# A quarter of the gates in each of the two attention phases of a graph network

### What is the reference?

```python
# x [12500,256], src/dst [200000] (dst sorted), edge_attr_64 [200000,64]; E = 200000 edges
h = relu(layernorm(x))
for W, al, ar in ((W1, al1, ar1), (W2, al2, ar2)):       # two attention layers, 4 heads of 64
    feat = (h @ W).reshape(N, 4, 64)
    e = leaky_relu(sum(feat*al)[src] + sum(feat*ar)[dst], 0.2)
    ex = exp(e - segment_max(e, dst)[dst])
    a = ex / segment_sum(ex, dst)[dst]
    h = elu(segment_sum(feat[src] * a, dst) (+ h in the second layer))
x = x + h
h = relu(layernorm(x))                                    # message layer
gate = sigmoid(silu(edge_attr_64 @ V1 + b1) @ V2 + b2)    # depends on the attributes alone
aggr = segment_sum(gate * h[src], dst)
x = x + h + silu(concat(h, aggr) @ U1 + c1) @ U2 + c2
```

### Which lines change?

- The copy of the attributes is issued in the first phase of the program (`pad_edges`), in eight shares and a rest, from ScalarE's queue, and no longer in the first attention phase.
- Both attention phases make and store a quarter of the gates: the first those of visits 0 to 3 of each iteration, the second those of visits 8 to 11. The message phase reads both back and makes those of visits 4 to 7 and 12 to 15.
- In the attention phases the gates that are turned, multiplied and put through the silu in iteration i belong to iteration i+1; their tanh runs at the start of iteration i+1. The places of the steps between the visits move.
- In the message phase, the first gate matmul stands behind both pairs of sums of a group of four visits, not between them; the next tables are loaded after the weighing of the third group, not of the first. Both tanhs stand ahead of the silus.

```diff
+EARLY = (0, 2)
+LATER = (1, 3)
...
-        self.share = e // self.NI // 16 * 16
+        self.COPIES = 8
+        self.share = e // self.COPIES // 16 * 16
...
 def pad_edges(...):            @block.scalar
             act.dma_start(M.attr[E:EB * P, :], M.zeros[:, :]).then_inc(M.attr_up, 16)
+            for n in range(S.COPIES):
+                share = slice(n * S.share, n * S.share + S.share)
+                act.dma_start(M.attr[share, :].rearrange("(a b) f -> a (b f)", a=16),
+                              attr[share, :].rearrange("(a b) f -> a (b f)", a=16)).then_inc(M.attr_up, 16)
...
 def attend(...):               # `if gates is not None` goes everywhere
-                sp.load(blocks, block_r[:, bass.ds(i * U, QUAD)])
+                sp.load(blocks, block_r[:, bass.ds(i * U + EARLY[layer - 1] * QUAD, QUAD)])
...
-                        sp.wait_ge(gates_up, 2 * i + 4)
-                        sp.dma_start(M.gates[bass.ds(i * P, P), :], ...
-                    if attr is not None:
-                        share = bass.ds(i * S.share, S.share)
-                        sp.dma_start(M.attr[share, :]..., attr[share, :]...).then_inc(M.attr_up, 16)
+                    sp.wait_ge(gates_up, 2 * i + 2)
+                    sp.dma_start(M.gates[layer - 1][bass.ds(i * P, P), :], ...
...                             @block.tensor
+            gate_turn(0, 0, 0)
+            gate_first(0)
+            for c in range(2):
+                gate_second(0, c)
...
-                            if u == 0:
-                                gate_turn(i, p, j)
-                            if u == 3:
-                                gate_first(i)
-                            if u in (8, 10):
-                                gate_second(i, (u - 8) // 2)
+                        if u == 3:
+                            gate_turn(i + 1, 1 - p, j + p)
+                        if u == 9:
+                            gate_first(i + 1)
+                        if u in (12, 14):
+                            gate_second(i + 1, (u - 12) // 2)
...                             @block.scalar
-                            if u == 6:
-                                silus(i)
-                            if u >= OWN - 2:
-                                tanh(i, p, j, u - (OWN - 2))
+                        if u == 1:
+                            for c in range(2):
+                                tanh(i, p, j, c)
                         if u == OWN - 1:
+                            silus(i + 1)
                             weights(i + 1, 1 - p)
...                             @block.vector
-                        if gates is not None and u == 1:
-                            gate_copy(i)
+                        if u == 7:
+                            gate_copy(i + 1)
...
 def pass_messages(...):
-    OWN = U // Q - 1
+    OWN = len(LATER)
...
-        rbf = sb("rbf", [P, 2, U - Q, NR])
-        early = sb("early", [P, 2, Q, F])
+        rbf = sb("rbf", [P, 2, OWN * Q, NR])
+        early = sb("early", [P, 2, len(EARLY), Q, F])
...                             @block.sync, tables(i, p)
-                sp.dma_start(early[:, p, :, :]..., M.gates[bass.ds(i * P, P), :]).then_inc(tables_up[p], 16)
+                for n in range(len(EARLY)):
+                    sp.dma_start(early[:, p, n, :, :]..., M.gates[n][bass.ds(i * P, P), :])\
+                        .then_inc(tables_up[p], 16)
...
-                    sp.wait_ge(weighed, i * (2 * U // Q) + 2)
+                    sp.wait_ge(weighed, i * (2 * U // Q) + 2 * EARLY[-1] + 2)
...                             @block.tensor
                         sums(q, p, s, 0)
-                        if n2:
-                            first(n2.number)
                         if n1:
                             second(n1.number, 1, n1.slot)
                         sums(q, p, s, 1)
+                        if n2:
+                            first(n2.number)
...                             @block.scalar
-            def quad(n, slot, last):
-                gates(n, 0)
-                if last:
-                    gates(n, 1)
+            def quad(n, slot):
+                for c in range(2):
+                    gates(n, c)
                 silus(n + 1, 1 - slot)
-                if not last:
-                    gates(n, 1)
...
 build:
-        pad_edges(nc, S, K, M, src, dst)
+        pad_edges(nc, S, K, M, src, dst, attr)
-        attend(nc, S, K, M, er3, acc, 1, attr)
         sort_attributes(nc, S, K, M, attr)
+        attend(nc, S, K, M, er3, acc, 1, (V1, b1, V2, b2))
-        attend(nc, S, K, M, er3, acc, 2, gates=(V1, b1, V2, b2))
+        attend(nc, S, K, M, er3, acc, 2, (V1, b1, V2, b2))
```

More of the change, by code:

```diff
@@ L156, in _, with pad_edges @@
             link.run(dve.memset(K.eps[:, :], EPS))
-def pad_edges(nc, S, K, M, src, dst):
+def pad_edges(nc, S, K, M, src, dst, attr):
     EB, E = S.EB, S.E
@@ L852, in _, with attend @@
             link.run(dve.tensor_tensor(er3[:, :, 2, :], rest[:, :, :], er3[:, :, 1, :], ALU.subtract))
-def attend(nc, S, K, M, er3, acc, layer, attr=None, gates=None):
+def attend(nc, S, K, M, er3, acc, layer, gates):
     NI = S.NI
@@ L913, in attend @@
         passed_pe, passed_pool = sem("passed_pe"), sem("passed_pool")
[L914 to L934, removed]
+        rbf = sb("rbf", [P, 2, QUAD, NR])
+        rbfT = sb("rbfT", [P, 2 * P])
+        hidden = sb("hidden", [P, 2, QUAD * P])
+        gate = sb("gate", [P, 2, QUAD, F])
+        V1 = sb("V1", [P, F])
+        V2 = sb("V2", [P, 2, F])
+        b1 = sb("b1", [P, 2])
+        b2 = sb("b2", [3, F])
+        b2_3 = sb("b2_3", [3, F], BF16)
+        b2_wide = sb("b2_wide", [P, F], BF16)
+        ones_wide = sb("ones_wide", [P, P], BF16)
+        part = sb("part", [3, F], BF16)
+        rest = hot[0:3, 0, 0:4, :].rearrange("p (a b) c -> p a (b c)", a=2)
+        psH = ps("psH", [P, 2, 512])
+        (gate_weights_up, gate_turned, gate_rbfT_up, gate_hidden_in, gate_hidden_up, gate_in, gates_up, bias_linked,
+         passed_gate) = (sem(n) for n in (
+             "gate_weights_up", "gate_turned", "gate_rbfT_up", "gate_hidden_in", "gate_hidden_up", "gate_in", "gates_up",
+             "bias_linked", "passed_gate"))
+        rbf_up = [sem(f"rbf_up{p}") for p in range(2)]
+        gate_stored = [sem(f"gate_stored{p}") for p in range(2)]
         CREDIT = BANKS
@@ L970, in _ @@
             tables(1, 1)
[L971 to L983, removed]
+            V1_d, b1_d, V2_d, b2_d = gates
+            blocks = [sp.alloc_register(f"sp{layer}_block{v}") for v in range(QUAD)]
+            for n in range(2):
+                sp.dma_start(V1[n * NR:n * NR + NR, :], V1_d).then_inc(gate_weights_up, 16)
+            sp.dma_start(V2[:, :, :], V2_d.rearrange("(k p) f -> p k f", p=P)).then_inc(gate_weights_up, 16)
+            sp.dma_start(b1[:, :].unsqueeze(2), b1_d.rearrange("(k p o) -> p k o", p=P, o=1), allow_slow_non_contiguous=True)\
+                .then_inc(gate_weights_up, 16)
+            sp.dma_start(b2[:, :], b2_d.rearrange("(o f) -> o f", o=1).broadcast_to([3, F])).then_inc(gate_weights_up, 16)
+            sp.wait_ge(tiles_up, 32)
+            sp.wait_ge(M.attr_up, S.attr_copies * 16)
+            attributes(0, 0)
+            attributes(1, 1)
             with sp.Fori(0, NI // 2) as j:
@@ L991, in _ @@
                     tables(i + 2, p)
-                    if gates is not None:
-                        sp.wait_ge(gate_turned, i + 1)
-                        attributes(i + 2, p)
-                        sp.wait_ge(gates_up, 2 * i + 4)
-                        sp.dma_start(M.gates[bass.ds(i * P, P), :], gate[:, p, :, :].rearrange("p v f -> p (v f)"))\
-                            .then_inc(gate_stored[p], 16)
-                    if attr is not None:
-                        share = bass.ds(i * S.share, S.share)
[L1000 to L1003, removed]
+                    sp.wait_ge(gate_turned, i + 1)
+                    attributes(i + 2, p)
+                    sp.wait_ge(gates_up, 2 * i + 2)
+                    sp.dma_start(M.gates[layer - 1][bass.ds(i * P, P), :], gate[:, p, :, :].rearrange("p v f -> p (v f)"))\
+                        .then_inc(gate_stored[p], 16)
             sp.wait_ge(tiles_up, 32)
             for p in range(2):
[L1006 to L1010, removed]
+                sp.dma_start(M.gates[layer - 1][(NI + p) * P:(NI + p + 1) * P, :], gate[:, p, :, :].rearrange("p v f -> p (v f)"))\
+                    .then_inc(gate_stored[p], 16)
+                sp.wait_ge(rbf_up[p], (NI // 2 + 1) * 16 * QUAD)
+                sp.wait_ge(gate_stored[p], (NI // 2 + 2) * 16)
                 sp.wait_ge(tables_up[p], (NI // 2 + 1) * 16 * TABLES)
@@ L1074, in gate_turn @@
                 hold(pe, rbf_up[p], j * (16 * QUAD) + 16 * QUAD, passed_gate)
-                pe.wait_ge(gates_up, 2 * i + 2)
+                if not (isinstance(i, int) and i == 0):
+                    pe.wait_ge(gates_up, 2 * i)
                 for k in range(2):
```

(54 more changed lines are left out.)

8 lines of the change are left out of this document (4 added, 4 removed).

### What did one profiled run look like?

The page is one execution under the profiler, slowest core; times in us unless marked ns, Lnnn a source line. Parts: engine busy times, 40 slices in busy tenths (PEclk is TensorE's granted clock), DMA queues, the critical chain, the costliest instruction groups (busy, mean ns, idle before and its releaser), DMA issues. The chain is left out here.

```text
span 8635.0 us, 165030 instructions
## 1 busy us (share of the span) xinstructions
PE 6635.2 (77%) x31396; PEld 4652.1 (54%) x31397; DVE 5864.4 (68%) x17070; ACT 4302.4 (50%) x13957; POOL 5352.8 (62%) x5301
## 2 busy tenths in 40 slices
PE   0547877778786568888888886069999999999989
PEld 0334444444443445555555554057777777777778
DVE  4357777778786577777777777856666666666633
ACT  0335555555554257778877776523333333333322
POOL 1057777777776177777777776156666666666621
PEclk9767676766667878889888898589999999999999
DMA  3335555555554345555555555644444444444433
GB/s 60 93 105 152 151 154 152 149 151 157 152 152 131 117 134 152 155 153 155 156 154 153 155 156 157 193 123 123 120 123 123 121 122 123 122 121 123 123 109 110
DMA packets 783659, 1173.34 MB, mean 136 GB/s; under 512 B 455521, under 2 KB 545042, under 8 KB 781924
## 3 DMA queue, kind: packets, MB, share of 16 engines
q0 software_dynamic: 266736, 753.44, 31.2%
q1 hardware_dynamic: 516804, 419.48, 16.6%
q10 hardware_dynamic: 80, 0.02, 0.0%
HBM read 1032.44 MB, written 192.74 MB: 142 GB/s over the span
## 5 line engine op out<-in xcount | busy, mean ns | idle before, releaser
L1022 POOL DMA_INDIRECT attend_G<-table,attend_index x3392 | 3411.5, 1006 | 1186.9 <-issue 874.6
L1071 PE MATMUL attend_psP<-attend_G,attend_hot 128*128 128x260 f32 x6656 | 2614.0, 513 | 347.7 <-DVE all_acc L1278 116.9
L1164 ACT ACTIVATE attend_G<-attend_G 128x64 f32<-128x64 f32 x9984 | 2427.2, 336 | 6.8
L1565 POOL DMA_INDIRECT messages_G<-h,messages_index x1696 | 1786.8, 1054 | 853.6 <-PE messages_psP L1619 434.3
L1071 PEld LDWEIGHTS attend_psP<-attend_G,attend_hot 128*128 128x128 f32 x6656 | 1383.3, 239 | 968.7 <-DVE all_acc L1278 416.7
L1278 DVE TENSOR_TENSOR all_acc<-all_acc,attend_psP 128x260 f32 x3120 | 1308.5, 419 | 181.0 <-PE attend_psP L1071 69.2
L1611 PE MATMUL messages_psG<-messages_W,messages_hidden 128*128 128x256 f32 x4992 | 1252.3, 380 | 0.0
L1611 PEld LDWEIGHTS messages_psG<-messages_W,messages_hidden 128*128 128x128 f32 x4992 | 855.4, 191 | 163.8 <-issue 0.3
L1656 ACT ACTIVATE messages_gate<-messages_psG 128x512 f32<-128x512 f32 x624 | 372.6, 597 | 1057.3 <-PE messages_psG L1611 1055.1
L1619 PE MATMUL messages_psP<-messages_G,messages_hot 128*128 128x256 f32 x3328 | 866.2, 383 | 0.0
L1721 DVE TENSOR_TENSOR all_acc<-all_acc,messages_psP 128x256 f32 x1664 | 695.9, 418 | 247.5 <-DVE messages_G L1703 85.7
(11 more groups left out here) (244 smaller groups left out, 7875.1 us busy)
## 6 DMA issues: line engine op xcount, KB each, us to landing
attend_local_b<-local_row SPq DMA_DIRECT2D x212, 512.0 KB
attend_G<-table,attend_index POOLq DMA_INDIRECT x3392
gates<-attend_gate SPq DMA_DIRECT2D x106, 512.0 KB
messages_early<-gates SPq DMA_DIRECT2D x106, 512.0 KB
attr<-in_edge_attr_dram SPq DMA_DIRECT2D x104, 480.0 KB
messages_rbf<-attr SPq DMA_DIRECT2D x1272, 32.0 KB
messages_G<-h,messages_index POOLq DMA_INDIRECT x1696
table<-project_row POOLq DMA_DIRECT2D x48, 520.0 KB, 3.4
```

Source lines behind the costliest of these rows:

```text
L1022: pool.indirect_dma_start(G[:, p, u, :], None, M.table, bass.IndirectOffsetOnAxis(index[:, p, u:u + 1], 0))\
L1071: pe.matmul(psP[:, u % BANKS, 0:ROW], hot[:, p, u, :], G[:, p, u, :], start=True, stop=True).then_inc(summed, 1)
L1164: ins = act.activation(row, row, ACT.Copy, scale=G[:, p, u, h * HW + D:h * HW + HW])
L1565: pool.indirect_dma_start(G[:, p, u, :], None, M.h3, bass.IndirectOffsetOnAxis(index[:, p, u:u + 1], 0))\
```

### What were the times without the change?

| | us |
|---|---|
| median of 3 runs | 8646.88 (8644.71 to 8648.25) |
| the profiled execution | 8637.02, span 8635.0 |

### Faster or slower?

The edit cost 11.3% of the run time.

| | before | after |
|---|---|---|
| median, us | 8646.28 (8644.71 to 8648.25, 4 runs) | 9627.6 (9584.51 to 9641.1, 4 runs) |
| ratio | | 1.1126 (95% interval 1.1091 to 1.1161) |
| profiled execution's span, us | 8635.0 | 9639.4 |

The change makes the kernel 11% slower. Busy time by stretch in the kernel after, one row from inside each of its three edge phases (first attention, second attention, messages); the columns are those of the earlier trace rows: stretch and length, busy us and instructions of TensorE, its weight loads, VectorE, ScalarE and GpSimd, granted clock, DMA share, GB/s.

The account below looks back on a forecast made before the run. The message phase was taken as bound by TensorE, with GpSimd the next floor, and the attention phases by the gathers. Message -260, first attention +60, second -10, copy +20: -190, so 8455 us, range 8320 to 8580.

Parts of the forecast that it names:

- the attention phases are bound by the gathers: Attention phases: gathers set the pace, 21.0 us an iteration without gates and 21.7 with; the first becomes like the second.
- +60: First attention phase: now making gates, it takes 0.6 us more in each of 104 iterations, some 60 us.
- the longer chain may give 10 us back: Second attention phase: drawing the gate steps out over a longer chain may save 10 us.
- The way to the other side: Attention silus ahead of exponentials add over 1.5 us an iteration, message phase stays at 24: about 8700 us; chance of slower 0.08.
- the +20 of the copy: Start of the program: the moved attribute copy delays small loads of the tables, 20 us more.
- to fall by 260 us: Message phase: 24.8 us an iteration becomes 22.3, 2.5 us less in 104 iterations, -260 us.
- The two idle times of TensorE behind the silus: Message phase: TensorE idles about 2 us twice an iteration behind four silus of 474 ns, giving 21.2 us.
- 17.2 us an iteration: Message phase: TensorE work left in an iteration after a third of the gate matmuls, with bias and turns, goes.
- The 5.2 us taken off: Message phase: a third of the gate matmuls, with bias and turns, leaves TensorE, about 5.2 us an iteration.
- 22.4 us: Message phase of the kernel before: TensorE's work in an iteration of 24.8 us.
- The fear of a lower clock: Message phase: a less busy TensorE may be granted less than 0.98, about 1 us more an iteration.
- the estimate of 330 us: Start of the program: the 51 MB copy at 153 GB/s takes 330 us and ends before the first attention phase.

### Why was the prediction wrong?

The prediction was 8455 us, 2% faster; measured were 9627.6 against 8646.3 us, 11% slower.

**The main cause** is where the change puts the gate steps of the attention phases, not that it adds gates to the first one. With all gate steps put back to the visits at which the kernel before had them in its second phase, and the gates still made in both phases, the kernel took 8731.9 us: the order costs 896 of 981 us.

Each iteration has a chain that crosses TensorE, VectorE and ScalarE several times: turn of the source terms, three small TensorE steps (behind visits 7, 9 and 11), exponentials of the next weights, the first sums with them, and the next turn. The engines run in order, so what stands between two of its links can lengthen it. The largest single growth comes from the second gate matmuls (3.9 us of TensorE), which the change puts behind visits 12 and 14, between the last of the three small steps and the first sums that use the new weights. From the start of the exponentials to the product after the last sum it was 1.30 us and is 4.76, of an iteration that grew from 21.9 to 26.1 us in the second phase; in the first it grew from 1.50 to 5.33 us, of 21.1 to 26.4. With these matmuls left out at their new place, and everything else as changed, the iteration took 22.5 us and the kernel 8889.4.

**Step that failed: "the attention phases are bound by the gathers", so the first becomes like the second.** For the amount of work it was about right: with the gate steps at their old visits the first phase takes 21.7 us an iteration with gates, and from its first gather to its last 91 us more than before, where +60 was forecast. It was used for the order too, and there it doesn't hold. The small wait of GpSimd for the sums (76 us in 1060) was read as slack. But the chain that every iteration runs through has next to no slack behind the exponentials: 3.9 us of matmuls put there cost 3.6 us an iteration (26.1 with them, 22.5 without). The term "the longer chain may give 10 us back" should have been worked out link by link from the order of the steps; it came out as +442 us (4.25 us in 104 iterations) in the second phase.

**The way to the other side that was named, silus ahead of the exponentials, was the wrong one, and its price was added up wrongly.** ScalarE does stand 229 us in 1060 waiting for the first matmul, the most striking row of the profile after. But the exponentials behind still wait 1.3 us more for VectorE's differences. With only the first matmul moved ahead of the turn, that ScalarE wait vanished, the wait for the differences grew to 7.5 us an iteration, and the kernel took 9859.2 us. With the second matmuls left out, the silus still stood ahead of the exponentials, and the iteration took 22.5 us. As for the price, 1.5 us in 208 iterations are 312 us and a message phase at 24 us gives 83 back; with the +20 of the copy that is about 8900 us, not the 8700 stated.

**The rest of the growth.** The 4.2 us of the second phase add up, from link to link, as follows.

- From the last small step to the product after the last sum: 3.8 us more, the second matmuls.
- From the first small step to the last: 0.8 us more. The first gate matmul behind visit 9, with its wait of 1.0 us for VectorE's copy, brings 2.9 us (5.17, against 2.23 with it moved ahead of the turn); 2.1 of that are offset, as the second matmuls, which had stood at visits 8 and 10, are gone from there.
- From the turn to the first small step: 1.6 us more, at half clock: the two records of one visit's sum take 1.23 us there, at a granted clock of 0.50, and 0.70 elsewhere, at 1.00. "TensorE: Matmul & The Clock Gate" of the Trainium skill, in "Part 1: The HAM clock gate", knows only two levels, 1.2 and 2.4 GHz; the granted clocks of 0.50 and 1.00 and the two durations agree.
- From the product after the last sum to the next turn: 2.0 us less, as the first gate matmul had stood there.

That the clock is not the main cause is shown by the kernel without the second matmuls: 0.75 granted and 22.5 us an iteration. But it has a part that stays open. With the turn, the copy and the matmuls at visits 2 to 10, the silus after visit 6, and only the tanhs left in the next iteration, the kernel took 9173.0 us. That is 441 us, or 2.2 us an iteration, over the order of before, and it lies between the turn and the second small step, where TensorE is at half clock; which of the moved steps keeps it there is open. So the second matmuls alone, moved back, were not tried, and how the 896 us divide between the steps is known only by the links.

**The message phase: the mechanism was right, the size too large.** It was to fall by 260 us and fell by 152. The two idle times of TensorE behind the silus were forecast at about 2 us each and are 1.73. The work left was put at 17.2 us an iteration and is 18.1 (824 of 1060 us busy, 23.3 us an iteration). The 5.2 us taken off were about right (5.0 measured); what they were taken from, 22.4 us, was too low. It came from the stretch 5600 to 8200 us, in which the first gather starts only at 5642. Inside the phase, in the kernel before, TensorE was busy 986.88 of 1060 us (the first number behind the length), 23.1 us of an iteration:

```profile
6000.00:7060.00 1060.00, 986.88 (x5213) 764.26 (x5214) 646.40 (x1325) 354.88 (x772) 721.53 (x684) 1.00 0.44 122
```

Not seen were two waits of 0.86 us for VectorE's additions, which come from the two pairs of sums now standing back to back. 18.1 + 3.5 + 1.7 are the 23.3. The fear of a lower clock was wrong: it is 1.00. With the first matmul back between the sums these waits are gone and the iteration takes 22.0 us; it then waits 1.3 us twice for VectorE's copy of the turned attributes instead.

**The copy was priced at +20 us and costs 137.** Moved alone, in the kernel before, it gives 8784.4 us. That its 51 MB end before the first attention phase was right (the DMA share is 0.84 in the first 200 us and 0.41 in the next; the estimate of 330 us was too long); that the start is a chain of small dependent loads was not weighed. Two loads that took 12.95 and 11.62 us of waiting take 67.62 and 101.72 beside the copy. "DMA: Bandwidth & Descriptors" of the Trainium skill says under "Issuing engines are not separate DMA queues" that DMAs of different issuing engines run on the same 16 DMA engines and interleave; that the copy on ScalarE's queue delays loads of SyncE's agrees.

With its gate steps at the old visits, then, the change would still not have paid (8731.9 against 8647.0 us): the message phase gives 151 us back, and the later start takes 147 and the gates of the first phase 91.

### What carries over to other kernels?

Before moving steps in a pipelined loop, follow the chain that each iteration hands to the next over all in-order engines, and ask between which two links a step will stand. Put ahead of the last small step of the chain, all gate steps together cost the first phase 0.9 us an iteration; the 3.9 us of second matmuls put behind it cost 3.6. That the engine which seems to lead waits little for another doesn't say how much longer that chain may grow. A bulk copy can be free beside a long steady loop (3 us here, within the difference of two traces) and dear beside a start of small dependent loads (137 us).

### What did the runs show of the hardware that was not expected?

A stretch at half clock (1.2 of 2.4 GHz) isn't priced by the mean granted clock. The first attention phase of the kernel before, at 0.70, had its iteration in 21.1 us, less than the second at 0.88 with its gates (21.9). With only the tanhs moved to the next iteration the mean was 0.86, with the old order 0.89; yet from the turn of the source terms to the second small step of the chain the first took 7.9 us and the second 5.7, and four records of the second matmul 1.91 against 1.03 us. Near means can thus go with 2.2 us of difference in an iteration of 22 to 24; that the clock alone makes this difference isn't shown, since the order of the steps differs too.

A copy of 51 MB on one engine's queue, with the DMA engines 0.84 busy over 200 us, raised two waits for another queue's loads (781 KB and less) from some 12 us to 68 and 102 us.
